# A GRU and feed-forward kernel: steps 3 to 9 on a bfloat16 copy of W_hh, the early x products re-dealt, and 28 unread products ahead of them

### Which function is being tuned?

```python
def cell(h, x):
    gi = x @ W_ih + b_ih          # W_ih, W_hh: 512 x 1536
    gh = h @ W_hh + b_hh
    i_r, i_z, i_n = jnp.split(gi, 3, axis=-1)
    h_r, h_z, h_n = jnp.split(gh, 3, axis=-1)
    r = jax.nn.sigmoid(i_r + h_r)
    z = jax.nn.sigmoid(i_z + h_z)
    n = jnp.tanh(i_n + r * h_n)
    h_new = (1.0 - z) * n + z * h
...
wq = jnp.round(jnp.tanh(w / (s + EPS))) * jnp.arctanh(s)   # s = mean |w|
...
swish = jax.nn.silu(_linear_bit(x, w1, g1))
x_v = _linear_bit(x, w2, g2)
h = swish * x_v
return _linear_bit(h, w3, g3)
...
x = x + ffn(scan(cell, cond_2048, x))    # x: 4 x 512 x 512
```

### Which lines change?

- The small inputs are loaded ahead of x on the queue of x and the weights, no longer on ScalarE's queue; `carry` comes after W_hh.
- TensorE multiplies ones by ones 28 times (bfloat16, 512 columns) before it waits for x; nobody reads the result.
- The x products of three steps are made together instead of five (`TOGETHER`); those of steps 3, 4 and 5 follow, with step 3's gates put in the middle of step 5's; those of 6 to 9 are dealt to steps 3 to 7 (`X_JOBS`).
- Steps 3 to 9 multiply a bfloat16 state by `whh_rough`, an unscaled bfloat16 copy of W_hh: GpSimd copies three of four parts, VectorE the last. Their gates are put from a bfloat16 copy of GpSimd (`round_gates`) by `by_h`, which needs the state's scale alone. GpSimd scales the x part of the candidate, one place at a time, between steps 6 and 15 (`scale_x`).
- W_hh's scale (`weight_bound`, `weight_scales`) is found in step 3, and its float16 copy made in steps 4 and 5; the 12 splits move to steps 5 to 10, the sums of |W1| from steps 4 on, two pieces a step, to steps 6 on, three a step.

```diff
@@ -105,8 +105,10 @@
     LOADS = 8
     SPLITS = 3 * KC
     RING = 3
-    AHEAD = 8
-    TOGETHER = 5
+    AHEAD = 6
+    TOGETHER = 3
+    ROUGH = 6
+    UNREAD = 28
     G3 = 3 * P
...
-        X_JOBS = [(BLIND + i, 1) for i in range(2 * (STEPS - AHEAD))]
         X_MATMULS = KC * KC
+        X_JOBS = {BLIND: [(6, 0), (6, 1)], BLIND + 1: [(7, 0)], BLIND + 2: [(7, 1), (8, 0)],
+                  BLIND + 3: [(8, 1), (9, 0)], BLIND + 4: [(9, 1)]}
 
         def x_home(i):
 
...
-        READY = (4, 20, 34)
+            return {7: 6, 8: 7, 9: 8}.get(i, 0)
+
+        def to_take(t):
+
+
+            return [t + 1] if TOGETHER + 2 <= t + 1 < STEPS and t > BLIND else []
+
+        READY = (6, 20, 34)
         MEAN = (12, 26, 40)
         AT_ONCE = 2
-        SPLIT_AT = (3, 3, 4, 4, 5, 5, 6, 6, 7, 8, 9, 10)
+        SPLIT_AT = (5, 6, 6, 7, 7, 8, 8, 9, 9, 10, 10, 10)
         LOG = MEAN[-1] + 1
         NEWTON = 3
...
-                return [m for m in (2 * since, 2 * since + 1) if 0 <= since < PIECES // 2]
+                return [m for m in range(3 * since, 3 * since + 3) if 0 <= m < PIECES]
             return [m for m in (3 * since, 3 * since + 1) if m < PIECES]
...
         def _(sp):
+            sp.dma_start(identf[:, :], ident).then_inc(small_in, 16)
+            sp.dma_start(b_in, b_rows).then_inc(small_in, 16)
+            sp.dma_start(b_to_in, b_to).then_inc(small_in, 16)
+            sp.dma_start(h_given[:, :, :], h0_t).then_inc(small_in, 16)
             sp.dma_start(xT[:, :, :], x_t.rearrange("(k p) n -> p k n", p=P)).then_inc(x_in, 16)
...
                 sp.dma_start(whh_raw[:, k, j, :], rows[k, :, j, :]).then_inc(whh_in[n], 16)
+            sp.dma_start(carry_h[:, :], carry).then_inc(carry_in, 16)
...
+            pool.memset(ones[:, :], 1.0)
             for i, value in enumerate((1.0 / D, 1.0 / H, EPS, -0.5, 0.0, ROUND, 1.0, -1.0)):
                 last = pool.memset(kconst[:, i:i + 1], value)
             last.then_inc(const_done, 1)
-            pool.wait_ge(small_in, 80)
+            pool.wait_ge(small_in, 64)
...
-            def scale_x(first, places):
-
-                pool.wait_ge(x_sb, first + len(places))
-                pool.tensor_scalar(gates[:, places[0]:places[-1] + 1, quarter(XN)],
-                                   gates[:, places[0]:places[-1] + 1, quarter(XN)], C, None, ALU.mult)\
+            def round_roughly(k):
+
+                pool.wait_ge(whh_in[k], 16)
+                pool.tensor_copy(whh_rough[:, k, :, :], whh_raw[:, k, :, :]).then_inc(rough_by_pool, 1)
+
+            def round_gates(t):
+
+                pool.wait_ge(x_sb, t + 1)
+                pool.wait_ge(hn_sb, 1)
+                at_least(pool, first_ps, main_count.inputs(t) - ROUGH)
+                pool.tensor_copy(rough_gates[:, (t - BLIND) % ROUGH, :], gates[:, place(t), 0:G3])\
+                    .then_inc(rough_gates_done, 1)
+
+            def scale_x(s):
+
+                pool.wait_ge(inner_done, s + 1)
+                pool.wait_ge(scales_done, 1)
+                pool.tensor_scalar(gates[:, s, quarter(XN)], gates[:, s, quarter(XN)], C, None, ALU.mult)\
                     .then_inc(xn_scaled, 1)
...
+                if BLIND < t + 1 < BASE:
+                    round_gates(t + 1)
...
+                if t + 1 == BLIND:
+                    round_roughly(t)
+                    round_gates(BLIND)
                 whole_state(t, BLIND <= t + 1 < LAST)
-                if t == BLIND - 1:
-                    pool.wait_ge(scales_done, 3)
-                    scale_x(0, [place(i) for i in range(AHEAD)])
-                for i in x_ready(t):
-                    scale_x(i, [place(i)])
+                if t < BLIND - 1:
+                    round_roughly(t)
+                if BASE - 4 <= t < BASE - 4 + STEPS:
+                    scale_x(t - BASE + 4)
                 if BASE <= t + 1 < LAST:
...
 
             def put_gates(t, c):
 
+                if c is main_count and t < BASE:
+                    pe.wait_ge(rough_gates_done, main_count.inputs(t))
+                    pe.matmul(all_sums(t)[:, HN:UPDATE, :], by_h[:, :], rough_gates[:, (t - BLIND) % ROUGH, 0:2 * P],
+                              start=True, stop=False, skip_group_check=True)
+                    pe.matmul(sums(t, UPDATE), by_h[:, :], rough_gates[:, (t - BLIND) % ROUGH, 2 * P:],
+                              start=True, stop=False, skip_group_check=True)
...
 
             pe.wait_ge(const_done, 1)
+            for _ in range(UNREAD):
+                pe.matmul(shift_bank[:, :], ones[:, 0:P], ones[:, :], start=True, stop=True, skip_group_check=True)
...
             x_matmuls(TOGETHER, None)
-            x_matmuls(TOGETHER + 1, 0)
-            to_row(rowm[:, KC:KC + 1], max_done, 2)
-            x_matmuls(TOGETHER + 1, 1)
-            everywhere(P + 1, 2)
-            for i in range(TOGETHER + 2, AHEAD):
-                x_matmuls(i, None)
-            pe.wait_ge(scales_done, 3)
-            pe.wait_ge(hn_sb, 1)
-            for t in range(BLIND - 1, MAIN):
+            x_matmuls(TOGETHER + 1, None)
+            pe.wait_ge(by_h_done, 1)
+            x_matmuls(TOGETHER + 2, 0)
+            put_gates(BLIND, main_count)
+            x_matmuls(TOGETHER + 2, 1)
+            for t in range(BLIND, MAIN):
                 s, mode = place(t), kind(t)
                 if t == BLIND:
-                    pe.wait_ge(whh_hi_done, KC + 1)
-                if mode != "blind":
-                    pe.wait_ge(change_done, main_count.inputs(t))
-                    first_products(t, change_hi[:, t % RING, :], whh_hi).then_inc(first_ps, 1)
-                    update_products(t, change_hi[:, t % RING, :], whh_hi).then_inc(update_ps, 1)
+                    pe.wait_ge(rough_by_pool, BLIND)
+                    pe.wait_ge(rough_by_dve, 2)
+                if t == BASE:
+                    pe.wait_ge(hi_by_act, 2)
+                    pe.wait_ge(hi_by_dve, 2)
+                pe.wait_ge(change_done, main_count.inputs(t))
+                state, w = (rough_change(t), whh_rough) if mode == "coarse" else (change_hi[:, t % RING, :], whh_hi)
+                first_products(t, state, w).then_inc(first_ps, 1)
+                update_products(t, state, w).then_inc(update_ps, 1)
+                if t == BLIND:
+                    to_row(rowm[:, KC:KC + 1], max_done, 2)
...
-                if (job := x_part(t, 0)) is not None:
+                for n, job in enumerate(X_JOBS.get(t, [])):
                     x_matmuls(*job)
+                    if t == BLIND and n == 0:
+                        everywhere(P + 1, 2)
+                if t + 1 == BASE:
+                    pe.wait_ge(scales_done, 3)
                 if t + 1 < MAIN:
                     put_gates(t + 1, main_count)
                 if s == STEPS - 1 and t + 1 < MAIN:
                     shift(t + 1, carry_h)
-                if (job := x_part(t, 1)) is not None:
-                    x_matmuls(*job)
...
+                    by = inv_h if mode == "coarse" else inv_c
                     act.wait_ge(first_ps, c.inputs(t))
-                    act.activation(reset, sums(t, RESET), ACT.Sigmoid, scale=inv_c).then_inc(reset_done, 1)
+                    act.activation(reset, sums(t, RESET), ACT.Sigmoid, scale=by).then_inc(reset_done, 1)
                     act.wait_ge(update_ps, c.inputs(t))
-                    act.activation(update, sums(t, UPDATE), ACT.Sigmoid, scale=inv_c).then_inc(update_done, 1)
-                    scale = inv_c
+                    act.activation(update, sums(t, UPDATE), ACT.Sigmoid, scale=by).then_inc(update_done, 1)
+                    scale = 1.0 if mode == "coarse" else inv_c
...
                 if t == 0:
-                    total_weight(0)
-                    total_weight(1)
                     act.wait_ge(hscale_sb, 1)
                     act.reg_load(neg_h, NEG_H[0:1, :].bitcast(I32))
-                if t == 1:
-                    total_weight(2)
-                if t == 2:
-                    total_weight(3)
-                    total_weight(4)
-                if t == BLIND:
-                    act.wait_ge(scales_done, 1)
-                    act.wait_ge(total_done, KC + 1)
-                    for k, j in ((0, slice(0, KC)), (1, slice(0, KC // 2))):
-                        act.activation(whh_hi[:, k, j, :], whh_raw[:, k, j, :], ACT.Identity, scale=W_SCALE)\
-                            .then_inc(whh_hi_done, 1)
+                    act.reg_load(inv_h, INV_H[0:1, :].bitcast(I32))
+                if t == BASE:
                     act.wait_ge(scales_done, 3)
                     act.reg_load(inv_c, INV_C[0:1, :].bitcast(I32))
                 step(t, kind(t), main_count)
+                if t < BLIND:
+                    total_weight(t)
+                if BLIND < t <= BLIND + 2:
+                    k = t - BLIND - 1
+                    act.wait_ge(scales_done, 1)
+                    act.wait_ge(total_done, BLIND)
```

(107 more changed lines are left out.)

49 lines of the change are left out of this document (25 added, 24 removed).

### Where does the old version spend its time?

One profiled execution on the slowest core, in us unless ns is written; L12 is line 12 of the kernel. 1 busy time (PEld: TensorE's weight loads), 2 busy tenths in 40 slices (PEclk: granted clock), 3 DMA queues, 4 the chain that ended last, 5 costly groups with the idle time before them and its releaser, 6 DMA issues.

```text
span 246.7 us, 7979 instructions; the slowest of 8 cores (242.2 to 246.7 us)
## 1 busy us (share of the span) xinstructions
PE 174.2 (71%) x3214; PEld 116.2 (47%) x3214; DVE 166.8 (68%) x476; ACT 145.2 (59%) x384; POOL 104.0 (42%) x224
## 2 busy tenths in 40 slices
PE   0299987696578887677877767874727716886890
PEld 0134434354457666566766656663525413343350
DVE  0013485878767887987788888567656765789831
ACT  2005554457686887876567797538565643678710
POOL 0001224344344434555555555338882902485200
PEclk9999999799999999999999999799785575999598
DMA  6999999800000466510054555000000000000011
GB/s 187 267 337 339 267 255 260 199 20 0 3 4 3 130 185 172 150 59 3 3 149 126 179 154 174 3 3 18 14 17 13 16 8 11 0 0 5 0 43 50
DMA packets 9223, 23.59 MB, mean 96 GB/s; under 512 B 1100, under 2 KB 3028, under 8 KB 9052
## 3 DMA queue, kind: packets, MB, share of 16 engines
q1 hardware_dynamic: 8716, 22.68, 31.6%
q10 hardware_dynamic: 464, 0.35, 0.5%
HBM read 21.98 MB, written 0.52 MB: 91 GB/s over the span
## 4 chain that ended last, share of the span: by engine, by line
DVE 25%; POOL 22%; PE 22%; issue 15%; ACT 7%; DMA 5%; SPq 1%; POOLq 1%; DVEq 0%; ACTq 0%
PE banks L609 7%; PE banks L651 6%; POOL room_a L442 5%; POOL share_old L432 5%; DVE change_flat L1060 5%; POOL states L452 4%; DMA stage<-w_ih 4%; PE banks L704 4%; DVE change_hi L1064 3%; DVE share_new L1045 2%; DVE late L1185 2%; ACT reset L846 2%; DVE inner L1037 2%; PE banks L634 2%; POOL at L488 1%
## 5 line engine op out<-in xcount | busy, mean ns | idle before, releaser
L651 PE MATMUL banks<-whh_hi,change_hi 128*32 128x256 f16 x752 | 31.3, 288 | 41.4 <-DVE change_hi L1064 40.3
L651 PEld LDWEIGHTS banks<-whh_hi,change_hi 128*32 128x32 f16 x752 | 16.6, 99 | 54.2 <-DVE change_hi L1064 51.1
L609 PE MATMUL banks<-stage 128*32 128x384 f32 x320 | 32.0, 541 | 10.7 <-DMA stage<-w_ih 10.7
L432 POOL TENSOR_TENSOR share_old<-update,states 128x128 f32<-128x128 f32 x45 | 21.1, 468 | 40.4 <-ACT update L848 38.1
L452 POOL TENSOR_TENSOR states<-share_new,share_old 128x128 f32<-128x128 f32 x50 | 22.7, 455 | 35.9 <-DVE change_flat L1060 33.1
L846 ACT ACTIVATE reset<-banks 128x128 f32<-128x128 f32 x47 | 13.0, 276 | 42.0 <-PE banks L651 42.0
L963 ACT ACTIVATE raw<-raw,at 128x512 f32<-128x512 f32 x48 | 31.7, 710 | 0.0
L634 PE MATMUL banks<-gates,identf 128*128 128x256 f32 x60 | 23.6, 478 | 0.0
L956 ACT ACTIVATE scr<-raw 128x512 f32<-128x512 f32 x38 | 23.3, 617 | 0.0
L609 PEld LDWEIGHTS banks<-stage 128*32 128x32 f32 x320 | 11.3, 119 | 25.3 <-issue 24.2
L1120 DVE TENSOR_SCALAR stage<-raw 128x512 bf16<-128x512 f32 x48 | 22.9, 476 | 0.0
(11 more groups left out here) (158 smaller groups left out, 363.8 us busy)
## 6 DMA issues: line engine op xcount, KB each, us to landing
raw<-w SPq DMA_DIRECT2D x24, 512.0 KB, 5.0
stage<-w_ih SPq DMA_DIRECT2D x4, 768.0 KB, 12.8
stage<-w_hh SPq DMA_DIRECT2D x3, 768.0 KB, 18.9
gains<-g SPq DMA_DIRECT2D x1, 1024.0 KB, 24.4
stage<-w_hh SPq DMA_DIRECT2D x2, 384.0 KB, 21.4
stage<-x_t SPq DMA_DIRECT2D x1, 640.0 KB, 7.0
gains<-g SPq DMA_DIRECT2D x2, 256.0 KB, 22.1
stage<-x_res SPq DMA_DIRECT2D x1, 512.0 KB, 6.1
```

The costliest lines, as they stand in the source:

```text
L432: pool.tensor_tensor(share_old[:, :], update, before, ALU.mult).then_inc(old_done, 1)
L609: return pe.matmul(x_home(i)[tile(j), P:], xT[:, k, tile(place(i))], wih[:, k, j, :], start=(k == 0), stop=(k == KC - 1), skip_group_check ...
L651: last = pe.matmul(all_sums(t)[tile(j), HN:UPDATE, :], state[:, tile(k)], w[:, k, j, 0:2 * P], start=False, stop=False, skip_group_check=True)
```

### What were the times without the change?

| what | value |
|---|---|
| time, median of 3 runs | 247.76 us (246.99 to 247.9) |
| the profiled execution's own time | 248.53 us |
| its span on the slowest core (core 7) | 246.7 us |
| spans of all cores | 242.2 to 246.7 us |
| busy: PE, PEld | 174.2 us (71%), 116.2 us (47%) |
| busy: DVE, ACT, POOL | 166.8 us (68%), 145.2 us (59%), 104.0 us (42%) |
| chain that ended last, by engine | DVE 25%, POOL 22%, PE 22%, issue 15%, ACT 7%, DMA 5% |
| mean granted TensorE clock, core 7 | 0.912 |

### What happened to the run time?

Slower: a run takes 1.0% more time than it did.

| | before | after |
|---|---|---|
| time, median | 247.33 us (246.96 to 247.9, 6 runs) | 249.75 us (6 runs); 249.34 us without the one at 258.64 (249.15 to 251.13) |
| ratio to before, 95% interval | | 1.0102 [1.0071, 1.0134] |
| the profiled execution's own time | 248.53 us | 251.13 us |
| its span on the slowest core | 246.7 us (core 7) | 248.9 us (core 1) |
| spans of all cores | 242.2 to 246.7 us | 242.6 to 248.9 us |

The change makes the kernel 1.0% slower.

A forecast was written before the change was run, and what follows sets the result against it. A serial chain of waits was taken to bound the kernel: 10 us gained by step 4's input, 3 us given back in steps 4 to 10, so 247.8 less 7, predicted 241.0 us, range 237.5 to 245.

The forecast's parts named there:

- the 10 us to be gained by step 4's input: Start of the chain through step 3: step 4's input at about 35 us instead of 44.85, 10 us gained.
- the 3 us to be given back behind it: Steps 4 to 10: x products, splits, x gates and sums lengthen the steps, giving 3 us back.
- the three blind steps: Steps ahead of step 3's input, with ScalarE sums over parts of W_hh at 1.48 us each: 8 to 9 us allowed.
- steps 4 to 10 at 3.9 us instead of 3.5: Step length with full x products, splits beside the x gates and three ScalarE sums a step: 3 us back.
- full x products in steps 5 and 6: TensorE in steps 5 and 6: each holds a full x product of 2.7 us, part of what is given back.
- The three sums a step: ScalarE sums three pieces a step instead of two, 0.61 us and a read each, part of the give-back.
- products together until 19 to 20 us: TensorE's 48 products for three steps take 8.1 us and end at 19 to 20 us, about 6 earlier.
- step 3's input near 28: After the first products and the three blind steps, step 3's input comes near 28 us.
- the unread products should have the clock up: TensorE's start: unread products raise the clock, so the first real products run at 0.17 us each, not half pace.
- Step 3 shorter, from 9.1 us to 7: Step 3 no longer waits for scales, 16-bit copies or scaling; input near 28, step 4's at about 35 us.
- What follows step 13 passes the delay on: After step 11's input, 7 us early: same chain, loads wait for its progress, so the gain reaches the end.
- The strongest way for the change to end slower: GpSimd's rough copies at 4 us each, steps 3 to 10 at 5 us: about 250 us; slower by over 0.5%: 0.04.

### Why was the prediction wrong?

The forecast was 241.0 us, 7 us won; measured were 249.75 against 247.33 us, 1.0% slower. Two terms of its sum failed: the 10 us to be gained by step 4's input, of which 4.2 came, and the 3 us to be given back behind it, where 6.3 were. Had either come as forecast, the cores would by their mean have been ahead at step 13. Means of the eight cores, from the profiled executions:

```
us                                     before   after   gained   forecast
VectorE takes the first x gates        26.3     23.5     2.9     about 6
the three blind steps from there       9.8      10.1    -0.3     length 8 to 9
step 3                                 9.2      7.6      1.6     length 7
all this: step 4's input               45.2     41.1     4.2     10
steps 4 to 10 together                 24.1     28.8    -4.7     -3
steps 11 and 12 together               5.9      7.5     -1.6     0
all this: step 13's input              75.3     77.4    -2.1     7
```

**The main cause is two costs of about 3 us each:** the splits of W_hh, placed late, and the small loads placed ahead of W_ih, with a fall of TensorE's clock behind the wait that they lengthen. The loss is 2.4 us. With the splits alone placed late the kernel before took 3.7 us longer, and with the small loads alone put back the kernel after had step 3's input 3.2 us earlier.

**The late splits.** The forecast had steps 4 to 10 at 3.9 us instead of 3.5, for splits, x gates, x products and sums together. They took 4.0 to 4.2 us each, and steps 11 and 12, for which nothing was given back, another 1.6 us together. The forecast counted VectorE's 0.82 us a split as work beside the chain. But two splits with an x gate, or three splits, stand in VectorE's line between a step's transpose and its candidate, 2.1 to 2.4 us where about 1.1 are free, and VectorE is the engine that the chain needs next. Placing the 12 splits at steps 5 to 10 alone, in the kernel before, took 250.77 against 247.06 us, ratio 1.0158 [1.01, 1.0216]; steps 4 to 12 grew by 2.6 us, mean of the cores. Cutting each split to 8 of 512 columns in the kernel after brought steps 4 to 12 from 36.0 to 36.5 us down to 32.3 to 33.3, on the cores whose clock was not held near 0.81. The change has to place the splits late: it finds W_hh's scale and makes the 16-bit copy only in steps 3 to 5, and step 11 needs all splits.

**An x product ahead of step 4.** Of the give-back 1.0 to 2.1 us are step 4's, 4.4 to 5.4 us instead of 3.4. The forecast named full x products in steps 5 and 6, but step 3 holds one too: on core 0 step 4's input is there at 38.42 us and its first product starts at 40.75, when TensorE has done with it. With splits of 8 columns step 4 was as long. This is read from the trace; no run moved that product.

**TensorE's clock in steps 7 to 12** was in no term. On core 1 it stood at 0.50 from 62 to 68 us and from 75 to 78 us, where the kernel before had 1.00. With unread products put in steps 7, 8 and 10, where TensorE otherwise stood, the clock held, step 9 took 4.0 instead of 4.8 us, and step 12 took 3.0 instead of 4.1 on the cores that had the second fall. The second fall is a consequence of the splits: with the splits moved late in the kernel before the clock fell near 75 us on four cores, where step 12 took 4.1 to 4.6 us, and with splits of 8 columns it fell there on none. The fall near 60 us is not theirs alone: with splits of 8 columns it stayed on five of six cores.

**The three sums a step** on ScalarE were named as a part of the give-back. Moved alone in the kernel before they cost nothing: 1.0013 [0.9994, 1.0033], with 0.40 us left on ScalarE before the next gate.

**The start: products together until 19 to 20 us, step 3's input near 28.** On core 0, with no fall of the clock at the start, VectorE takes the first of these products at 20.61 us, 0.6 us later than the forecast; on core 1 it takes them at 26.33. The blind steps behind them took 10.1 us on every core, for a forecast of 8 to 9; the kernel before has 9.8 there, so the allowance was too small. So step 3's input came at 30.7 and 36.4 us. Two things failed besides. First, the first product starts 1.1 us later, mean of the cores: the four small loads are issued ahead of W_ih on SyncE's queue, each 0.4 to 0.5 us, so that its first load is issued at 3.02 us instead of 1.23. The timeline of SyncE, core 7 of the kernel before, then core 1 of the kernel after:

```profile
1.23 2.11 SPq L373 DMA_DIRECT2D stage<-w_ih  x4
```

```profile
0.73 0.37 SPq L378 DMA_DIRECT2D identf<-ident  x1
1.16 0.48 SPq L379 DMA_DIRECT2D room_a<-b_rows  x1
...
2.11 0.40 SPq L381 DMA_DIRECT2D h_given<-h_t  x1
2.55 0.43 SPq L382 DMA_DIRECT2D stage<-x_t  x1
3.02 0.97 SPq L384 DMA_DIRECT2D stage<-w_ih  x2
```

The forecast never priced them. Put back on ScalarE's queue, they let the first product start at 11.2 us again, mean of the cores. Over all eight profiled executions the means are 11.2 to 11.5 us with these loads there and 12.0 to 12.4 with them on SyncE's queue, 0.8 us apart. Second, "the unread products should have the clock up" held on two cores of eight. On core 1 they end at 10.35 us, TensorE stands 2.46 us until W_ih is there, the clock falls to half between 13 and 14 us, and after some nine more busy microseconds it is still at half. On cores 0 and 6, with no fall at the start, the first twelve products take 2.14 us, against 3.33 on core 1, and step 3's input comes 5.7 us earlier. The Trainium skill, "TensorE: Matmul & The Clock Gate", in the section "HAM oscillation — how this bites in real kernels", tells of products that start at half clock after a wait for a transfer, again at each wait. The trace agrees on six cores. On cores 0 and 6 it does not: they stood 1.53 and 2.91 us, core 6 longer than core 1, and kept their clock. Without the unread products no core's recorded clock fell, but the first twelve products ran as slowly, 3.6 to 4.1 us.

With the small loads back on ScalarE's queue VectorE took the first products at 19.4 to 22.1 us, near what the forecast had. Two cores had the fall, step 3's input came at 30.3 instead of 33.5 us by the mean of the cores, and the latest at 32.1 instead of 36.4. The two cores whose clock was not held near 0.81 in any of that kernel's five executions span 241.6 us by the mean, 3.4 us less than in the kernel after and 1.6 less than in the kernel before on the same chip.

**Step 3 shorter, from 9.1 us to 7.** This step of the forecast was near: it took 7.2 to 7.7 us, with no wait for scales, 16-bit copies or scaling, and GpSimd's rough copies took 1.48 us each, under half of the bound of 4 us. A fall of the clock in steps 3 and 4, 3.4 to 6.8 us on every core, is in this; the forecast had none, and no run kept the clock up there.

**What follows step 13 passes the delay on**, as forecast: 167.6 to 169.9 us from there to the end, against 167.7 to 171.3 before. The strongest way for the change to end slower was forecast as slow GpSimd copies and steps 3 to 10 stretched to 5 us by full x products and triple sums, at 250 us. That the time is nearly this is luck: the copies were fast, the triple sums free, and steps 4 to 10 took 4.0 to 4.2 us. Of the ways named, only a full x product, ahead of step 4, cost something.

### What carries over to other kernels?

In a serial chain, side work is free only in the gap in which its own engine waits for the others: here one split of 0.8 us between transpose and candidate was free in a step of 3.0 us, two made it 3.4 to 3.5 us, two with an x gate 3.7 to 4.0 and three 4.1 to 4.2. When a change moves the point at which something can begin, count what then has to be crowded in before the same deadline, and read each of those steps on the engine that the chain needs next. Loads that nobody waits for early still delay those behind them on the same queue: price each issue (0.4 to 0.5 us here) before placing them ahead of the load that starts the chain. Products made to keep TensorE's clock up should reach to the first real product on every core, for a stop before it can undo them, and the slowest core sets the time.

### What did the runs show of the hardware?

- How long TensorE stood between the unread products and the first real one told where the clock fell, nearly without exception. In the four profiled executions with unread products (the kernel after, and it with the small loads back, with TensorE kept busy and with splits of 8 columns) the 14 cores that stood 0.09 to 1.95 us kept their clock, and of the 18 that stood 1.97 to 3.69 us 17 had the fall; the exception stood 2.91 us.
- A fall of the granted clock went on through dense work: on cores 1, 4 and 5 of the kernel after TensorE was busy all the time from 14 to 23 us at 0.50, while on cores 2, 3 and 7 the same fall was over by 15 to 17 us. One program on one chip so spread step 3's input over 5.7 us, 30.7 to 36.4.
- The recorded clock does not show the slow first start: on core 7 of the kernel before it reads 1.00 from 11 to 16 us, while 40 entries take 5.91 us, and later 48 take 4.05 us. The durations have to be read beside it.
- A split of 512 columns takes 0.84 us and one of 8 columns 0.28 us, means of 12: a third of its price does not go with its columns.
